# Joining value sums to the attention contraction, moving setup waits, and interleaving two stages of an audio tower

### What is the reference?

```python
h = tok(x)                                   # x [64, 20000]
#   125 frames of 100 samples every 160, window, rfft, |.|^2, mel (40), log(. + 1e-6), dct (13), @ w_proj + b_proj
h = h + attn(layernorm(h))                   # h [64, 125, 192]
#   q, k, v = x @ Wq, x @ Wk, x @ Wv         12 heads of 16; f(.) below with M = 64 features
#   dash = (16 ** -0.25 * q_or_k) @ proj.T; diag = 0.5 * 16 ** -0.5 * sum(q_or_k ** 2)
#   stab = max over features (queries), max over features and positions (keys)
#   f = M ** -0.5 * (exp(dash - diag - stab) + 1e-4)
#   d_inv = 1 / (qp @ sum_s kp); ctx = kp^T @ v; out = (qp @ ctx) * d_inv; out @ Wo
h = h + ffn(layernorm(h))
#   gate = softmax(relu(x @ Wg1 + bg1) @ Wg2 + bg2); the best 2 of 3 experts, softmax of their gates
#   q, k = x @ Wqk + bqk, 3 experts of 64; expert 0: conv of 3 taps on q; expert 1: 4 more keys (masked)
#   y_e = softmax(causal(q_e @ k_e^T / 8)) @ (x @ Wv[e] + bv[e]); concat(y_e * w_e) @ Wp + bp
```

### What does the change do?

- The value sums (the product of ones with the values of each element) are made in the last token steps, copied by ScalarE, split into three bf16 parts by GpSimd, and sent by one DMA into row 125 of the values. The key tiles get a row of ones there, so the context's own matmuls add the sums, and the matmul of ones in every step is gone.
- The factor 1e4 becomes a bias of the exponentials; the offsets are added with the opposite sign, in two operations instead of three, of which the queries' one is on GpSimd.
- The keys' maxima are spread over the rows by a transpose of a broadcast column, in unused columns of the maxima's banks, not by a diagonal and a matmul.
- In the first five steps the four maxima of a step use four banks.
- The waits for zeroed tiles and for the feed-forward setup stand where the tiles are first used. GpSimd still makes them first.
- The attention and feed-forward steps are cut into pieces that alternate in the joined steps. On TensorE and VectorE the attention's last piece, the projection and its addition to h, comes after the first feed-forward piece; ScalarE issues the first piece of the next attention step ahead of the feed-forward step.

```diff
+                att["sync"](sp)
                 pipeline(sp, mix["sync"](sp), BATCH, 8, FFN_SKEW)
...
             @block.tensor
             def _(pe):
-                joined(pe, att["tensor"](pe), mix["tensor"](pe))
+                att0, att1 = att["tensor"](pe)
+                mix0, mix1, mix2 = mix["tensor"](pe)
+
+                def att_step(t, j, i):
+                    att0(t, j, i)
+                    att1(t, j, i)
+
+                def mix_step(t, j, i):
+                    mix0(t, j, i)
+                    mix1(t, j, i)
+                    mix2(t, j, i)
+
+                def both(b, t):
+                    att0(b, b % 4, b // 4)
+                    mix0(t, t % 8, t // 8)
+                    att1(b, b % 4, b // 4)
+                    mix1(t, t % 8, t // 8)
+                    mix2(t, t % 8, t // 8)
+
+                joined(pe, att_step, mix_step, both)
 
             @block.scalar
...
+                def opening_piece(b):
+                    att0(b, b % 4, b // 4)
+
+                def both(b, t):
+                    att1(b, b % 4, b // 4)
+                    att0(b + 1, (b + 1) % 4, (b + 1) // 4)
+                    mix0(t, t % 8, t // 8)
+
...
+def joined(eng, att, mix, both, before=None):
...
         att(t, t % 4, t // 4)
     ramp = -(-FFN_SKEW // 8)
+    if before is not None:
+        before(start)
     for t in range(8 * ramp):
-        b = start + t
-        if b < BATCH + ATT_SKEW:
-            att(b, b % 4, b // 4)
-        mix(t, t % 8, t // 8)
+        both(start + t, t)
...
 
+            def value_sums(k):
+                lo, hi = (0, BATCH // 2, BATCH - G)[k], (BATCH // 2, BATCH - G, BATCH)[k]
+                if k == 0:
+                    pe.wait_ge(a_h, NG)
+                pe.wait_ge(g_yk, hi // G)
+                n = lo * (NY + 1) % (BATCH // 2 * (NY + 1))
+                for r in range(3):
+                    nc.tensor.matmul(B_HY[min(k, 1)][0:1, n:n + (hi - lo) * (NY + 1)], onesb[0:S, 0:1], yk_all[0:S, lo:hi, r, :],
+                                     start=(r == 0), stop=(r == 2), skip_group_check=True)
...
+    def dash_bank(t, c):
+        wide = isinstance(t, int) and t < WIDE
+        return (B_M[0], B_M[1], B_C, B_T)[c] if wide else B_M[c % 2]
...
+
+    def sync(sp):
+        sp.wait_ge(g["sum"], 8)
+        sp.dma_start(yk_all[S:SP, :, :, :].rearrange("p b r n -> p b (r n)"), zt_all[0:1, :, YS:YS + 3 * R1]).then_inc(ysum_in, 16)
+        sp.wait_ge(ysum_in, 16)
+
     def tensor(pe):
-        pe.wait_ge(g["zero"], 6)
-        pe.wait_ge(d["clear"], 1)
 
         def dash(t, c):
             w = (w_q0, w_ke)[c // 2]
-            if due(4 * t + c - 1):
-                pe.wait_ge(d["max"], 4 * t + c - 1)
-            nc.tensor.matmul(B_M[c % 2][0:S, 0:HALF], ysT_all[:, t, :], w[0:KY, (c % 2) * HALF:(c % 2 + 1) * HALF],
+            lag = 3 if isinstance(t, int) and t < WIDE else 1
+            if due(4 * t + c - lag):
+                pe.wait_ge(d["max"], 4 * t + c - lag)
+            nc.tensor.matmul(dash_bank(t, c)[0:S, 0:HALF], ysT_all[:, t, :], w[0:KY, (c % 2) * HALF:(c % 2 + 1) * HALF],
                              start=True, stop=True).then_inc(p["dash"], 1)
 
...
-                if due(t - CT):
-                    with apart(pe, t - CT) as count:
-                        pe.wait_ge(d["cbd"], 1)
-                        pe.wait_ge(d["cbd"], count)
-                with apart(pe, 4 * t) as count:
-                    pe.wait_ge(d["max"], 1)
-                    pe.wait_ge(d["max"], count)
-                nc.tensor.transpose(B_C[0:G * HEADS, MB:MB + S], mxk[:, :, :].rearrange("p b h -> p (b h)"),
-                                    ident[0:S, 0:S]).then_inc(p["mxT"], 1)
             if there(t, BATCH):
...
+            if j == 0 and there(t - 4, BATCH):
+                with apart(pe, 4 * t) as count:
+                    pe.wait_ge(d["max"], 1)
+                    pe.wait_ge(d["max"], count)
+                nc.tensor.transpose(B_M[1][0:G * HEADS, MB:MB + S], mxk[:, :, :].rearrange("p b h -> p (b h)"),
+                                    ident[0:S, 0:S]).then_inc(p["mxT"], 1)
...
-                    pe.wait_ge(d["stab"], 2 * i - 1)
-                if j == 1 and there(t - 5, BATCH):
-                    pe.wait_ge(d["off"], 3 * i)
                 pe.wait_ge(g["kl"], b + 1)
                 if due(b) and (isinstance(b, int) or (j - CT) % 4 in (1, 2)):
                     pe.wait_ge(d["cbd"], b)
                 y = yk_all[:, bass.ds(b, 1), :, :].rearrange("p b r n -> p b (r n)")
-                nc.tensor.matmul(B_C[:, 0:HH * 3 * R1], onesb[0:S, :], y.broadcast_to([S, HH, 3 * R1]),
-                                 start=True, stop=False, skip_group_check=True)
+                if opening(b):
+                    pe.wait_ge(ysum_in, 16)
+                    pe.wait_ge(g["zero"], 11)
                 for n in range(HH):
                     for x in (kh, kl):
                         last = nc.tensor.matmul(B_C[:, n * 3 * R1:(n + 1) * 3 * R1],
                                                 x[(j - CT) % 2][:, n * 128:(n + 1) * 128], y[:, 0, :],
-                                                start=False, stop=(x is kl), skip_group_check=True)
+                                                start=(x is kh), stop=(x is kl))
...
+                    pe.wait_ge(d["stab"], 1)
+                    pe.wait_ge(d["stab"], count)
+                nc.tensor.transpose(B_M[0][0:S, MB:MB + G * HEADS], stab[:, :].broadcast_to([G * HEADS, S]),
+                                    ident[0:G * HEADS, 0:G * HEADS]).then_inc(p["stab"], 1)
             if there(t, BATCH):
                 dash(t, 2)
...
                 dash(t, 3)
+        def step1(t, j, i):
...
                                             start=(n == 0), stop=(n == 1))
                 last.then_inc(p["proj"], 1)
-            if j == 0 and there(t - 4, BATCH):
-                if there(t - CT, BATCH):
-                    pe.wait_ge(d["cbd"], t - CT + 1)
-                pe.wait_ge(d["stab"], 2 * i)
-                nc.tensor.matmul(B_C[0:S, MB:MB + G * HEADS], ones[0:G * HEADS, 0:S], stabd[:, :], start=True, stop=True)\
-                    .then_inc(p["stab"], 1)
...
             act.wait_ge(p["eq"], 2 * b + 1 + half)
             nc.scalar.activation(qf[u % 4][:, 3 * half:3 * half + 3, 0:S],
-                                 B_X[half][:, 0:3 * S].rearrange("p (n s) -> p n s", n=3), ACT.Exp).then_inc(a["eq"], 1)
+                                 B_X[half][:, 0:3 * S].rearrange("p (n s) -> p n s", n=3), ACT.Exp,
+                                 bias=ln4[:, :]).then_inc(a["eq"], 1)
...
+            if opening(t):
+                for half in range(2):
+                    nc.scalar.activation(whole(half), sums(half), ACT.Copy).then_inc(a["ysum"], 1)
             b = t - BK
...
                 keys(t - KQ, j - KQ, 0)
             b = t - Z
...
         def step(t, j, i):
-            if j == 0 and there(t - 4, BATCH):
-                if due(i):
-                    dve.wait_ge(p["mxT"], i)
-                nc.vector.reduce_max(stab[:, :], B_C[0:G * HEADS, MB:MB + S], AX).then_inc(d["stab"], 1)
-                if due(2 * i - 1):
-                    dve.wait_ge(d["stab"], 2 * i - 1)
-                nc.vector.tensor_scalar(stabd[:, :], ident[0:G * HEADS, 0:G * HEADS], stab[:, 0:1], None, ALU.mult)\
-                    .then_inc(d["stab"], 1)
-            if j == 1 and there(t - 5, BATCH):
-                grp = bass.ds(t - 5, G)
-                nc.vector.tensor_scalar(off0[:, :, :], dg_all[:, grp, :], -0.5, LN_1E4, ALU.mult, ALU.add)\
-                    .then_inc(d["off"], 1)
-                if due(3 * i - 2):
-                    dve.wait_ge(d["off"], 3 * i - 2)
-                nc.vector.tensor_tensor(off[:, :, 0, :], off0[:, :, 0:HEADS], mx_all[:, grp, 0:HEADS], ALU.subtract)\
-                    .then_inc(d["off"], 1)
-                if due(i):
-                    dve.wait_ge(p["stab"], i)
-                nc.vector.tensor_tensor(off[:, :, 1, :], off0[:, :, HEADS:2 * HEADS],
-                                        B_C[0:S, MB:MB + G * HEADS].rearrange("p (b h) -> p b h", b=G), ALU.subtract)\
-                    .then_inc(d["off"], 1)
...
+            if j == 0 and there(t - 4, BATCH):
+                if there(t, BATCH):
+                    dve.wait_ge(p["dash"], 4 * t + 2)
+                else:
+                    dve.wait_ge(p["mxT"], i)
+                nc.vector.reduce_max(stab[:, :], B_M[1][0:G * HEADS, MB:MB + S], AX).then_inc(d["stab"], 1)
...
+            if j == 0 and there(t - 4, BATCH):
+                if there(t, BATCH):
+                    dve.wait_ge(p["dash"], 4 * t + 3)
+                else:
+                    dve.wait_ge(p["stab"], i)
+                nc.vector.tensor_tensor(off[:, :, 1, :], dg_all[:, bass.ds(t - 4, G), HEADS:2 * HEADS],
+                                        B_M[0][0:S, MB:MB + G * HEADS].rearrange("p (b h) -> p b h", b=G), ALU.add)\
```

(159 more changed lines are left out.)

27 lines of the change are left out of this document (13 added, 14 removed).

### What did one profiled run look like?

One profiled execution on the slowest core, in us unless ns is written; L12 is line 12 of the kernel. 1 busy time (PEld: TensorE's weight loads), 2 busy tenths in 40 slices (PEclk: granted clock), 3 DMA queues, 4 the chain that ended last, 5 costly groups with the idle time before them and its releaser, 6 DMA issues.

```text
span 665.3 us, 18976 instructions
## 1 busy us (share of the span) xinstructions
PE 618.0 (93%) x5460; PEld 492.7 (74%) x5460; DVE 552.6 (83%) x1809; ACT 491.0 (74%) x1633; POOL 296.9 (45%) x513
## 2 busy tenths in 40 slices
PE   5899369999999999999988879999999999999997
PEld 2554225677888778878776668888888888888875
DVE  1689978999999999999987578888888888888663
ACT  3899315888888888888877457888777777777774
POOL 2234424766666666666677233333333323333220
PEclk9999655999999999999999999999999999999999
DMA  5420000000000000000000000000000000000001
GB/s 119 113 73 13 0 1 1 2 1 1 0 0 0 0 0 0 0 0 0 0 1 2 2 1 13 26 24 23 23 23 23 23 22 21 21 22 24 25 29 36
DMA packets 19822, 11.83 MB, mean 18 GB/s; under 512 B 10222, under 2 KB 19496, under 8 KB 19788
## 3 DMA queue, kind: packets, MB, share of 16 engines
q1 hardware_dynamic: 18848, 11.23, 6.3%
q10 hardware_dynamic: 940, 0.17, 0.2%
HBM read 5.15 MB, written 6.14 MB: 17 GB/s over the span
## 4 chain that ended last, share of the span: by engine, by line
PE 77%; DVE 5%; ACT 3%; issue 1%; POOL 1%; DVEq 0%; POOLq 0%; ACTq 0%
PE bank L725 8%; PE bank L1197 7%; PE bank L837 7%; PE bank L1151 6%; PE bank L1210 6%; PE bank L825 5%; PE bank L1174 5%; PE bank L1161 3%; PE bank L740 3%; PE bank L733 3%; PE bank L1183 3%; PE bank L791 3%; PE bank L773 2%; PE bank L1172 2%; PE bank L1134 2%; PE bank L1163 2%
## 5 line engine op out<-in xcount | busy, mean ns | idle before, releaser
L1019 POOL TENSOR_TENSOR kl<-kf,kh 125x768 f16<-125x768 f32 x64 | 105.1, 1642 | 9.4 <-POOL kh L1013 0.3
L1414 POOL TENSOR_TENSOR f_rstd<-f_vare,neg_half 125x1 f32<-125x1 f32 x64 | 35.5, 554 | 131.7 <-DVE f_vare L1333 131.5
L861 ACT ACTIVATE qf<-bank 128x375 f32<-128x375 f32 x128 | 62.2, 486 | 21.5 <-PE bank L740 20.9
L857 ACT ACTIVATE kf<-bank 125x384 f32<-125x384 f32 x128 | 63.0, 493 | 17.6 <-PE bank L733 17.6
L1013 POOL CAST kh<-kf 125x768 f16<-125x768 f32 x64 | 52.7, 824 | 47.3 <-PE bank L791 39.8
L908 DVE TENSOR_REDUCE mxk<-bank 125x6 f32<-125x384 f32 x128 | 65.6, 553 | 4.1 <-PE bank L725 2.2
L1261 ACT ACTIVATE f_prob<-bank,f_nmax 125x125 f32<-125x125 f32 x192 | 67.0, 359 | 2.4 <-DVE f_nmax L1329 1.8
L908 DVE TENSOR_REDUCE mx_all<-bank 125x384 f32 (+1 forms) x128 | 66.9, 528 | 0.6 <-PE bank L725 0.4
L958 DVE TENSOR_REDUCE cbd<-bank 64x90 f32<-64x270 f32 x128 | 55.2, 432 | 1.2 <-PE bank L791 0.2
L837 PE MATMUL bank<-w_vo,rnT 84*125 84x192 f32 x256 | 53.3, 331 | 2.6 <-ACT rnT L895 2.6
L1210 PE MATMUL bank<-f_wp,f_mixT 128*125 128x192 f32 (+1 forms) x256 | 52.9, 328 | 0.5 <-ACT f_mixT L1251 0.5
(11 more groups left out here) (219 smaller groups left out, 2106.4 us busy)
## 6 DMA issues: line engine op xcount, KB each, us to landing
out<-h_all SPq DMA_DIRECT2D x64, 93.8 KB
xg<-in_x SPq DMA_DIRECT2D x16, 195.3 KB
f_w<-in_f_w SPq DMA_DIRECT2D x1, 304.0 KB
f_w<-in_f_w SPq DMA_DIRECT2D x2, 152.0 KB
wqk_a<-in_wq SPq DMA_DIRECT2D x1, 144.0 KB
wqk_a<-in_wk SPq DMA_DIRECT2D x1, 144.0 KB
wv_a<-in_wv SPq DMA_DIRECT2D x1, 144.0 KB
projb<-in_projb SPq DMA_DIRECT2D x1, 144.0 KB
```

What stands on the lines that cost most here:

```text
L857: nc.scalar.activation(kf[u % 2][:, half * HALF:(half + 1) * HALF], B_X[half][0:S, 0:HALF], ACT.Exp).then_inc(a["ek"], 1)
L861: nc.scalar.activation(qf[u % 4][:, 3 * half:3 * half + 3, 0:S], B_X[half][:, 0:3 * S].rearrange("p (n s) -> p n s", n=3), ACT.Exp).then_i ...
L1019: nc.gpsimd.tensor_tensor(kl[(j - KQ) % 2][:, :], kf[(j - KQ) % 2][:, :], kh[(j - KQ) % 2][:, :], ALU.subtract).then_inc(g["kl"], 1)
```

### What were the times without the change?

| stretch, us from the start | PE busy | DVE busy | ACT busy | POOL busy | granted clock |
|---|---|---|---|---|---|
| 100 to 110 | 9.07 | 8.94 | 5.56 | 3.02 | 0.50 |
| 200 to 250 (attention loop) | 49.75 | 48.91 | 40.63 | 33.95 | 1.00 |
| 350 to 370 (joined steps) | 16.61 | 14.19 | 14.06 | 13.77 | 1.00 |
| 370 to 390 (joined steps) | 15.86 | 13.06 | 9.68 | 3.37 | 1.00 |
| 390 to 410 | 16.91 | 16.18 | 13.39 | 5.80 | 1.00 |
| 450 to 600 (feed-forward loop) | 150.00 | 125.07 | 119.20 | 48.84 | 1.00 |

### What was expected?

The bound differs by stretch: in the attention loop TensorE and VectorE, both nearly full; in the joined steps a chain through ScalarE. 667.7 - 8.5 (loop) - 4 (start and first steps) - 4 (joined steps) = 651 us, range 643 to 659 us.

### Faster or slower?

The kernel now needs 3.6% less time.

The changed kernel takes 643.64 us (median, 642.55 to 644.06) where the kernel before took 667.55 us in the same comparison: ratio 0.9638, 95% interval 0.9621 to 0.9655, 23.9 us less. The profiled executions have spans of 642.3 us and 665.3 us, 23.0 us apart.

A forecast was written before the change was run, and what follows sets the result against it.

The forecast's parts named there:

- the loop: Attention loop: TensorE and VectorE both shrink by nearly 0.6 us per four steps; with shared-bank waits, 8.5 us less.
- the joined steps: Joined steps (340 to 410 us): issuing nT first on ScalarE saves 0.35 us in each of some 12, 4 us.
- the first steps: Early attention steps: four banks save 0.5 us, VectorE being already busy most of each step.
- the matmul of ones: Every attention-loop step: removing this 270-column matmul takes 0.12 us off the chain of waits.
- VectorE's gain: Every fourth attention-loop step: VectorE loses L918, L922 and L926, 0.240 + 0.216 + 0.209 = 0.66 us.
- ScalarE's order: Joined steps: f_zTh (0.38 us) no longer precedes nT on ScalarE; 0.35 us from each of some 12, 4 us.
- strongest way to a slower kernel: Joined steps: TensorE waits for f_z ahead of the projection in 16 steps, 18 us, giving 673 us; chance of slower 0.03.
- The start: Attention's start: TensorE's 4.73 us wait behind GpSimd's memsets moves away, VectorE's bank clearing (0.48 us) stays; 3.5 us less.
- The value sums: End of token stage: sums fit TensorE's idle time, their GpSimd split has until the eighth step; 0.

### Why was the prediction right, and in which steps it was wrong?

The prediction was 651 us, with 643 to 659 us as its range; the kernel takes 643.64 us, 23.9 us less than before, where 16.5 us had been forecast. The direction was right. The time lies just inside the range, 0.6 us from its end: the sum was 7.4 us too high, and it is the width of the range that holds the result. The terms for the loop, for the joined steps and for the first steps were too small.

**The main cause: VectorE's stream in the attention loop.** The loop won 10.9 of the profile's 23.0 us, and the rework of the keys' maxima and offsets won it. With that part alone put back the kernel took 658.07 us, and its loop took 209.28 us against 209.29 us before the change and 198.44 us after. The prediction took both TensorE and VectorE as limits and reckoned 0.6 us for four steps, 8.5 us in all; measured were 0.85 us (16.43 to 15.58 us). The starts of VectorE's instructions, among which no wait for TensorE is marked, add up to 16.42 us before and 15.54 us after. Two steps of the prediction failed:

- It priced the matmul of ones at 0.12 us in every step, since the chain of waits listed it. The steps without offset work took 3.82 us before and 3.82 us after without it: VectorE's instructions alone fill 3.82 us there, and TensorE's with that matmul are about as long (3.82 to 3.88 us a step in the kernel with the matmul put back). With the matmul put back into the changed kernel it took 647.97 us, 4.3 us more. But with the old offsets its absence won nothing in the loop: four steps took 16.43 us with the matmul and without it. The matmul is worth 0.32 us in four steps only once VectorE's stream is short: the gains are joint, not additive, and the chain of waits named one engine out of two that were level.
- It took VectorE's gain as the sum of the mean durations, 0.66 us. What counts is by how much an instruction delays the next. Three independent spare instructions of the same shapes cost 0.35 us in four steps (650.61 us); the removed ones cost 0.85 us net of what replaced them. Most of the difference shows where an instruction waited for the result of the one before it: 0.35 us to the next start against 0.11 us for an independent pair of the same shapes, and 0.31 against 0.14 us for the reduction of the keys' maxima. The rest, about 0.1 us, was not traced.

The Trainium skill, page Perfetto Trace Analysis, section Optimization Strategies, advises to optimise the engines that block the critical path when the matmul engine waits for others. The traces here agree only in part: TensorE was 49.75 us of 50 busy and on the chain, and still the part that counted was VectorE's.

**The joined steps: 7.1 us, forecast 4.** These are the steps in which the attention drains while the feed-forward part fills. The forecast named ScalarE's order as the source: a copy of 0.38 us (the feed-forward's transposed row) ahead of nT, the copy that the attention waits for, in 12 steps. With ScalarE's order alone put back the kernel took 645.44 us, 1.8 us more. The larger part, 4.5 us (648.16 us), comes from the order on TensorE and VectorE, which the forecast had not counted as a gain and had made its strongest way to a slower kernel (18 us, if TensorE waited for the feed-forward's normalised row in each step). TensorE did not stall for that row: it was busy for 9.57 of 10 us from 340 to 350 us. The plain joined steps went from 4.25 to 3.66 us, since VectorE now does the statistics of another row, which is long ready, before the projection is there, not after it. With both orders put back the kernel took 650.59 us, 7.0 us more, and the stretch from step 63 to joined step 16 took 72.72 us, where it was 73.16 us before the change and 66.04 us after, so this stretch is accounted for.

**The start: 3.3 us, forecast 3.5.** TensorE's first attention matmul moved from 86.91 to 83.59 us. This step held in the main: the 4.73 us wait for GpSimd's memsets is gone, read from the two traces; it was not tried by itself. The size is known to about 1 us only: in the five other kernels whose program is the same up to here, the first matmul came at 83.50 to 84.62 us.

**The first twelve steps: 1.6 us, forecast 0.5.** The first steps went from 2.62 to 2.32 us each. Before, VectorE waited 0.21 us for TensorE in each of them, and with four banks that wait no longer shows. This too is read from the traces: the rework of the offsets takes part in it (with it put back, step 12 comes 1.2 us later), and the share of the banks was not separated. TensorE's granted clock takes part as well, which the forecast did not consider: it is 0.50 in these steps until it rises, after 116 us before the change, after 112 us in the changed kernel, and after 108 us in the kernel with ScalarE's order alone put back, whose program is the same up to step 12. In that order (busy time of PE, PEld, DVE, ACT and POOL with instructions in brackets, granted clock, DMA share and GB/s):
```profile
116.00:120.00 4.00, 3.89 (x49) 2.77 (x46) 3.83 (x9) 3.39 (x9) 3.71 (x5) 0.88 0.01 4
112.00:116.00 4.00, 3.90 (x45) 2.58 (x43) 3.88 (x9) 3.84 (x11) 3.55 (x4) 0.83 0.02 6
108.00:112.00 4.00, 3.73 (x38) 2.50 (x36) 3.61 (x9) 3.70 (x9) 3.35 (x5) 0.96 0.00 0
```
In the last of them the stretch took 39.45 us against 40.31 us in the changed kernel, so 0.9 us of it goes with the clock's rise, the program being the same.

**The value sums: forecast 0, measured about 0.5 us.** Most of the new matmuls fill TensorE's gaps at the end of the token stage, but the last of them end at 83.29 us, 0.5 us after VectorE's last copy. Before the change VectorE cleared its bank 83.42 - 82.28 = 1.14 us after the start of that copy, and in the changed kernel it does so 83.73 - 82.11 = 1.62 us after. The 3.3 us of the start are net of this. The lines before, then after:
```profile
82.28 0.68 DVE L668 CAST ysT_all<-bank 84x500 bf16<-84x500 f32 x1
83.42 0.48 DVE L903 MEMSET bank<- 128x512 f32 x1 [0.47 <-PEq L351]
...
81.93 1.36 PE L494 MATMUL bank<-yk_all,onesb 125*1 125x420 bf16 x6
82.11 0.68 DVE L747 CAST ysT_all<-bank 84x500 bf16<-84x500 f32 x1
```
It is read from these lines and was not tried by itself. The sums' transfer was short (2.4 us from issue to landing), and no wait for it shows.

What stays open: each exponential of the attention became about 90 ns longer, which fills ScalarE to 47.10 of 50 us. Whether that costs anything in the joined steps was not tried.

### What carries over to other kernels?

Where two engines are level, a saving on one shows up only when the other is shortened too: add up the delays from start to start on each engine and compare the sum with the measured step, and do not go by the chain of waits alone. Price small instructions by the delay to the next start, and look first for those that wait for each other's results. Where two stages overlap, put the second stage's independent work into the time in which an in-order engine would wait for the first stage's result.

### What did the runs show of the hardware?

- A bias read from a tile makes ScalarE's exponentials longer: 493 to 584 ns for 384 elements and 486 to 576 ns for 375, with nothing else changed in shape. The Trainium skill, page ScalarE: Activation LUTs, section What ACT_TABLE_LOAD costs, states about 93 ns for each such operand; the trace agrees, with 91 and 90 ns.
- On VectorE a 125x96 instruction of 0.20 us delays a successor that does not need its result by 0.11 us, while before the change an instruction of the same shape (L922, 0.20 us) delayed the one that waited for its result by 212.05 - 211.70 = 0.35 us.
- TensorE's granted clock fell at the end of the joined steps of the changed kernel, in a stretch in which it was busy for 2.36 of 4 us. With the matmul of ones put back TensorE was busy for 2.36 us from 370 to 374 us too, and the clock stayed at 1.00. The stretches of the changed kernel from 366 to 374 us (columns as above; a granted clock of 0.50 is 1.2 GHz and 1.00 is 2.4 GHz):
```profile
366.00:370.00 4.00, 2.36 (x14) 1.74 (x13) 2.81 (x10) 0.74 (x3) 0.29 (x1) 0.92 0.00 0
370.00:374.00 4.00, 4.00 (x22) 3.53 (x22) 2.46 (x9) 1.48 (x4) 2.00 (x9) 0.66 0.00 0
```
There the 224-column matmuls took 0.41 us each, and 0.27 us each from 373.7 us on, when the clock was back. Joined steps 12 to 16 took 16.65 us; in the kernel with both orders put back, whose clock stayed at 1.00 from 360 to 390 us, they took 16.17 us, so about 0.5 us was lost here.
